# A token, attention and expert layer: attention's opening under the token phase, one layer norm shared with the experts, and tail tiles of 32 rows packed into one

## The chip, the cores and the metric

The kernel runs on one core of one Trainium2 chip. The metric is device time in microseconds (us), the median of three runs; lower is better. Engines are called PE (TensorE; PEld is its weight load), DVE (VectorE), ACT (ScalarE), POOL (GpSimd) and SP (SyncE, which here only issues DMAs).

## The reference, cut to what matters

```python
def tok(xyz, freq_bands, W):                 # 8 x 512 rows of 192 from 8 x 3 x 512 x 192
    xb = 2.0 * jnp.pi * xyz[..., None] * freq_bands            # 6 bands
    feat = jnp.concatenate([jnp.sin(xb), jnp.cos(xb)], axis=-1).reshape(b, n, -1)
    return jnp.einsum('bnf,of->bno', feat, W)
def attn(x, w_qkv, w_o):                     # 12 heads of 64
    q, k, v = (qkv[:, :, 0], qkv[:, :, 1], qkv[:, :, 2])       # qkv = x @ w_qkv
    attn = jax.nn.softmax(q @ k.T / sqrt(64), axis=-1)
    return (attn @ v) joined over heads @ w_o
def ffn(x, phi, w1, b1, w2, b2):             # 4 experts of 256 slots, hidden 768
    logits = jnp.einsum('bnd,esd->bnes', x, phi)
    dispatch = jax.nn.softmax(logits, axis=1)                  # over the 544 rows
    combine = softmax(logits over all 1024 slots)
    slots = jnp.einsum('bnd,bnes->besd', x, dispatch)
    h = jax.nn.gelu(slots @ w1 + b1);  y = h @ w2 + b2
    return jnp.einsum('besd,bnes->bnd', y, combine)
h = concatenate([tok(x), txt], axis=1)       # 8 batches of 512 + 32 = 544 rows, 192 wide
h = h + attn(layernorm(h));  h = h + ffn(layernorm(h))
```

## The kernel before

The 544 rows of a batch stand in five tiles: four of 128 rows and a tail of 32 (`TQ`). All of `h` for the eight batches stays in on-chip memory. Three phases follow each other, each a block of its own: every engine ends its part before the next block starts anywhere. Inside a block each engine runs its own program in a fixed order, and semaphores (wrapped in `Tally`) tie the programs together. Loops over batches (`Fori`) are rolled.

**Token phase** (`tok_phase`). Fifteen units a batch: DVE makes the turns, ACT the sines (L183 to L190), PE multiplies them with the weights (L228, 432 products a batch), ACT copies the sums to `h` (L199).

**Attention** (`attn_phase`). Products of full precision are made of rounded parts: a high part in the fast format (fp32r), written by ACT, and a low part, the difference, written by DVE. Before its loop the phase loads the weights of q, k and v into `stage` (the space of `prob`), splits them (ACT L617 and L619, DVE L706 and L708), clears padding on POOL (L518 to L530), takes the layer norm of batch 0 (`LayerNorm.whole`), turns it (TR steps, L739) and makes the first pair of heads' q and k (QK steps, L775). SP then stacks q and k by DMA (L496 to L505) for the products of scores. The order of the loop is a table by hand, `ATTN_STAGES`: for each head and engine a string of steps. S is a tile of scores (PE L786 and L787, DVE row maximum L677, ACT exponential L582). T turns the probabilities: T0 the tail's 32 columns of all tiles (L803, five transposes of 32 rows), T1 to T5 the others (L808, four transposes each); ACT writes the high part (L589), DVE the low part (L684). p or P is a tile of the product with the values (PE L820 with the high part, L822 with the low part, each for two halves of the rows); `at_v_s` holds the high and the low part of the values side by side, so that two products give all terms. Y is the output projection. E steps are extra work: in stage 0 they make the values (PE L761, ACT L568, DVE L663, one step for each tile), in stages 6 to 8 the layer norm of the next batch (at the last batch, of batch 0 again), in stages 10 and 11 its TR and QK. A slot of two PSUM buffers comes free only when its last reader is done (`wait_slot_free`), and the same holds for banks.

**Experts** (`ffn_phase`). The opening loads phi and w1 into the space of `logit` and `comb`, clears padding, takes the layer norm of batch 0, turns it, and splits phi and w1 (ACT L1065 to L1069, DVE L1140 to L1146), then clears rows of `logit` on DVE (L1150, L1151). The loop goes through `ffn_order()`: L (logits, L1240), LT (turned logits, DVE maximum L1181, ACT exponential L1091), DT (dispatch turned back; ACT high part L1100, DVE low part L1176), SL (slots = rows times dispatch, L1240: three products for each of five tiles, so 15, with 32 rows in the last three), CT (combine turned), H, Y and O. Four PSUM slots are taken in turn. After the last LT step ACT makes the five exponentials of combine (L1118).

The code of one SL step's products, and of the wait by which a slot comes free:

```python
for t, tq in enumerate(TQ):
    high = dispatch(t, u[2])
    parts += [(hn_h[0:tq, t, ds], high), (hn_l[0:tq, t, ds], high),
              (hn_h[0:tq, t, ds], dt_low[0:tq, t, :])]
...
tally.wait(pe, b, count - (tally.per if k < back else 0))
```

## Time and profile before

| what | us |
|---|---|
| median of three runs | 2633.57 (2631.47 to 2634.07) |
| the profiled execution, its own time | 2631.46 |
| its span, first to last instruction | 2629.7 |
| PE busy, weight loads busy | 2452.1 (93%), 2242.0 (85%) |
| DVE, ACT, POOL busy | 1772.1 (67%), 1475.7 (56%), 237.4 (9%) |
| PE's clock granted, mean | 0.985 of full speed |

A row of the timeline gives the start of a group of instructions of one line, its length, the engine, the line, the operation, output<-input, the shapes and their count; behind it, in brackets, the idle time of that engine just before and what ended it. A matmul row's length includes its way through the array, so that matmuls overlap: what one costs is the distance from its start to the next start. The time is that of the whole device program, so the span and some 2 us around it.

### The profile page before, as it was taken

How to read it: one execution, taken by the hardware profiler on the slowest of the kernel's cores; microseconds unless marked ns; L12 is line 12 of the kernel's file. 1: busy time of each engine (PE TensorE's matmuls, PEld its weight loads, DVE VectorE, ACT ScalarE, POOL GpSimd, SP SyncE). 2: the span in 40 equal slices, each digit the busy share in tenths (PEclk: the TensorE clock that was granted, in tenths of full speed). 3: DMA queues.
4: the chain of work that ended last, by engine and by line, in shares of the span. 5: the costliest groups of instructions: out<-in, count | busy, mean ns of one | idle time of the engine just before them, and what ended most of it. 6: DMA issues, size and time to landing. Idle time of an engine off the chain costs nothing. (4 is left out here: it accounts for less than half of the span.)

```text
span 2629.7 us, 50583 instructions
## 1 busy us (share of the span) xinstructions
PE 2452.1 (93%) x16424; PEld 2242.0 (85%) x16424; DVE 1772.1 (67%) x3347; ACT 1475.7 (56%) x3125; POOL 237.4 (9%) x371
## 2 busy tenths in 40 slices
PE   8999999977999989898998989989689999999999
PEld 8999999976888888787887888888668987898788
DVE  8988888845767767676676767767565345535543
ACT  4444444425767767676776767767554344435442
POOL 0000000010111111111011111111110001001100
PEclk9999999987999999999999999999899999999999
DMA  3000000012212222121222212222300000000000
GB/s 120 20 20 20 16 20 20 8 54 57 60 44 57 53 56 65 45 65 44 59 50 53 61 41 64 50 59 65 128 1 7 6 0 6 6 6 0 6 6 6
DMA packets 52332, 100.43 MB, mean 38 GB/s; under 512 B 9264, under 2 KB 13872, under 8 KB 50864
## 3 DMA queue, kind: packets, MB, share of 16 engines
q1 hardware_dynamic: 52144, 98.11, 14.5%
q8 instruction: 95, 1.56, 0.3%
q14 instruction: 93, 0.76, 0.1%
HBM read 26.49 MB, written 3.34 MB: 11 GB/s over the span
## 5 line engine op out<-in xcount | busy, mean ns | idle before, releaser
L228 PE MATMUL tok_acc<-tok_w,tok_feat 128*128 128x192 f32 x3456 | 565.1, 327 | 10.1 <-ACT tok_feat L183 10.1
L228 PEld LDWEIGHTS tok_acc<-tok_w,tok_feat 128*128 128x128 f32 x3456 | 563.6, 191 | 11.3 <-issue 10.1
L677 DVE TENSOR_REDUCE at_negmax<-at_slot 128x1 f32<-128x544 f32 (+1 forms) x480 | 341.9, 712 | 137.2 <-PE at_slot L787 132.8
L684 DVE TENSOR_TENSOR at_pt_l<-at_bank,at_pt_h 128x512 fp32r<-128x512 f32 (+3 forms) x672 | 363.8, 554 | 76.9 <-ACT at_pt_h L589 67.2
L582 ACT ACTIVATE at_prob<-at_slot,at_negmax 128x544 f32<-128x544 f32 (+1 forms) x480 | 341.0, 711 | 130.3 <-DVE at_negmax L677 129.2
L589 ACT ACTIVATE at_pt_h<-at_bank 128x512 fp32r<-128x512 f32 (+3 forms) x672 | 317.4, 488 | 108.0 <-PE at_bank L808 90.4
L808 PE MATMUL at_bank<-at_ident,at_prob 128*128 128x128 f32 (+1 forms) x1920 | 294.0, 275 | 36.2 <-DVE at_pt_l L684 35.3
L786 PE MATMUL at_slot<-at_k_s,at_q_s 128*128 128x272 f32 (+1 forms) x960 | 292.4, 323 | 25.2 <-issue 16.4
L808 PEld LDWEIGHTS at_bank<-at_ident,at_prob 128*128 128x128 f32 (+1 forms) x1920 | 205.3, 131 | 75.0 <-issue 64.2
L820 PE MATMUL at_o<-at_pt_h,at_v_s 128*128 128x272 f32 x960 | 264.9, 301 | 0.0
L544 POOL TENSOR_TENSOR h<-at_scaled,h 128x192 f32 (+1 forms) x288 | 162.7, 593 | 1122.1 <-ACT at_scaled L609 1122.1
L787 PE MATMUL at_slot<-at_k_z,at_q_s 128*128 128x272 f32 (+1 forms) x960 | 260.3, 290 | 0.0
L822 PE MATMUL at_o<-at_pt_l,at_v_s 128*128 128x272 f32 x960 | 251.7, 288 | 0.0
L183 ACT ACTIVATE tok_feat<-tok_turn 128x1024 f32<-128x1024 f32 x96 | 101.5, 1058 | 232.7 <-PE tok_acc L228 209.6
L786 PEld LDWEIGHTS at_slot<-at_k_s,at_q_s 128*128 128x128 f32 (+1 forms) x960 | 167.7, 175 | 48.2 <-issue 18.4
L156 DVE SCALAR_TENSOR_TENSOR tok_turn<-tok_x,tok_freq,tok_whole 128x512 f32<-128x512 f32 x240 | 169.7, 749 | 46.0 <-ACT tok_feat L186 25.0
L820 PEld LDWEIGHTS at_o<-at_pt_h,at_v_s 128*128 128x128 f32 x960 | 180.8, 188 | 2.8 <-DVE at_pt_l L684 1.7
L822 PEld LDWEIGHTS at_o<-at_pt_l,at_v_s 128*128 128x128 f32 x960 | 181.2, 189 | 0.0
L787 PEld LDWEIGHTS at_slot<-at_k_z,at_q_s 128*128 128x128 f32 (+1 forms) x960 | 168.3, 175 | 4.2
L836 PE MATMUL at_slot<-at_wo,at_o_s 128*128 128x192 f32 x768 | 142.9, 329 | 11.0 <-ACT at_o_s L593 6.4
L1210 DVE TENSOR_TENSOR ff_y<-ff_slot,ff_b 128x192 f32<-128x192 f32 x64 | 19.9, 352 | 173.2 <-PE ff_slot L1320 173.2
L836 PEld LDWEIGHTS at_slot<-at_wo,at_o_s 128*128 128x128 f32 x768 | 122.5, 190 | 16.4 <-issue 8.0
(177 smaller groups left out, 4457.5 us busy)
## 6 DMA issues: line engine op xcount, KB each, us to landing
at_k_s<-at_qk_h SPq DMA_DIRECT2D x196, 136.0 KB, 2.4
at_q_s<-at_qk_h SPq DMA_DIRECT2D x98, 136.0 KB, 2.3
at_q_s<-at_q_l SPq DMA_DIRECT2D x98, 136.0 KB, 2.4
at_k_z<-at_k_l SPq DMA_DIRECT2D x98, 136.0 KB, 2.4
tok_x<-in_x_dram SPq DMA_DIRECT2D x40, 256.0 KB, 2.7
tok_w<-in_w_tok_dram SPq DMA_DIRECT2D x4, 1152.0 KB, 9.6
out_dram<-h SPq DMA_DIRECT2D x8, 384.0 KB, 2.7
at_prob<-in_w_qkv_dram SPq DMA_DIRECT2D x2, 1152.0 KB, 6.3
```

The costliest lines, as they stand in the source:

```text
L156: dve.scalar_tensor_tensor(turn[:, s, jj, :], x[:, c, :], freq[:, j:j + 1], whole[:, jj, :], ALU.mult, ALU.subtract).then_inc(turn_ok.sem, 1)
L228: last = pe.matmul(acc[t][:, 0:D], feat[:, s, kind, jj, t * P:(t + 1) * P], w[:, k, :], start=(k == 0), stop=(k == NKU - 1))
L582: act.activation(prob[0:tq, n % 2, i, :].rearrange("p (a n) -> p a n", a=2), slot_view(slot_of[step], tq, HALF), ACT.Exp, bias=negmax[0:tq ...
L589: last = act.activation(dst, src, ACT.Copy)
L677: dve.tensor_reduce(negmax[0:tq, n, i:i + 1], slot_view(slot_of[step], tq, HALF), AXXY, ALU.max, negate=True).then_inc(max_ok.sem, 1)
L684: last = dve.tensor_tensor(dst, src, high.bitcast(F32), ALU.subtract)
L786: pe.matmul(slot[0:tq, a, 0:HALF], q_s[:, par, e, q], k_s[:, par, e, k], start=True, stop=False)
L787: last = pe.matmul(slot[0:tq, a, 0:HALF], q_s[:, par, e, q], k_z[:, par, e, k], start=False, stop=True)
L808: last = pe.transpose(bank[0:kw, t * P:(t + 1) * P], prob[:, n % 2, t, (i - 1) * P:(i - 1) * P + kw], ident[:, :])
L820: pe.matmul(o_ps[:, a, 0:HALF], v_s[:, t, n, :], pt_h[:, t, q], start=(t == 0), stop=False)
L822: last = pe.matmul(o_ps[:, a, 0:HALF], v_s[:, t, n, :], pt_l[:, t, q], start=False, stop=(t == NTILE - 1))
L836: last = pe.matmul(dst, o_s[:, rows], wo[:, n, :], start=True, stop=True)
```

## The change

Five things are done.

1. `ident`, the layer norm's buffers and `hn` are made once (`Rows`) and serve attention and experts. The experts' opening takes no layer norm of its own: the one that attention's last batch makes for batch 0 is used.
2. Attention's opening moves into the token phase (`Lead`). SP loads the weights there through one buffer, one half after the other; ACT makes the high parts between units of the last batch; POOL makes the low parts; the last batch is taken out of the loop on PE, and ten transposes of the layer norm of batch 0 stand before its last unit.
3. The values' tail: probabilities' high part stands in rows 0 to 31 and the low part in rows 32 to 63 of one tile, and the values' tail is written twice, in both groups of rows, by ACT and DVE. One product for each half takes the place of two. T0's transposes take all 128 rows and 128 columns (rows above 32 are zeros, later ones write over what is not wanted).
4. The slots' tail: high, high and low of dispatch stand in three groups of 32 rows, against high, low and high of the rows; one product over 96 rows takes the place of three. ACT writes one more copy of the tail in each DT tail step and in L of the tail.
5. Clearing of padding: attention's on POOL at its start, in a new order; the experts' `logit` and `comb` on POOL after the split of w1.

```diff
+            sp.dma_start(stage[:, :], w0_d).then_inc(lead.w_in[0], 16)
...
+            sp.wait_ge(lead.w_lo, 1)
+            sp.dma_start(stage[:, :], w1_d).then_inc(lead.w_in[1], 16)
...
+            pool.wait_ge(lead.w_hi, 1)
+            pool.tensor_tensor(lead.w0l[:, :], stage[:, :], lead.w0h[:, :].bitcast(F32),
+                               ALU.subtract).then_inc(lead.w_lo, 1)
+            pool.wait_ge(lead.w_hi, 2)
+            pool.tensor_tensor(lead.w1l[:, :], stage[:, :], lead.w1h[:, :].bitcast(F32),
+                               ALU.subtract).then_inc(lead.w_lo, 1)
+            ln.scale(pool, -1)
...
+            dve.wait_ge(rows.ident_ok, 5)
+            dve.wait_ge(txt_in, 16)
+            acc_out.wait(dve, 0, 4)
+            ln.whole(dve, -1, 0)
...
-            units(NB - 1, range(2, NU))
+            act.wait_ge(lead.w_in[0], 16)
+            act.activation(lead.w0h[:, :], stage[:, :], ACT.Copy).then_inc(lead.w_hi, 1)
+            units(NB - 1, range(2, 8))
+            act.wait_ge(lead.w_in[1], 16)
+            act.activation(lead.w1h[:, :], stage[:, :], ACT.Copy).then_inc(lead.w_hi, 1)
+            units(NB - 1, range(8, NU))
...
+                    if final and u == NU - 2:
+                        lead_rows()
...
-                        for a in range(2):
+                        for a, rows in ((a, rows) for rows in v_rows(t) for a in range(2)):
                             src = v_halves(t)[a][0:TQ[t], 0:6 * HD].rearrange("p (h n) -> p h n", n=HD)
-                            last = act.activation(v_s[0:TQ[t], t, 6 * a:6 * a + 6, 0:HD], src, ACT.Copy)
+                            last = act.activation(v_s[rows, t, 6 * a:6 * a + 6, 0:HD], src, ACT.Copy)
...
-                                last = pe.transpose(bank[0:kw, t * NT:(t + 1) * NT],
-                                                    prob[0:NT, n % 2, 4, t * P:t * P + kw], ident[0:NT, 0:NT])
+                                last = pe.transpose(bank[0:kw, t * NT:t * NT + P],
+                                                    prob[:, n % 2, 4, t * P:t * P + kw], ident[:, :])
...
-                            pe.matmul(o_ps[:, a, 0:HALF], v_s[:, t, n, :], pt_h[:, t, q],
-                                      start=(t == 0), stop=False)
-                            last = pe.matmul(o_ps[:, a, 0:HALF], v_s[:, t, n, :], pt_l[:, t, q],
-                                             start=False, stop=(t == NTILE - 1))
+                            last = pe.matmul(o_ps[:, a, 0:HALF], v_s[:, t, n, :], pt_h[:, t, q],
+                                             start=(t == 0), stop=(t == NTILE - 1))
+                            if t < NTILE - 1:
+                                last = pe.matmul(o_ps[:, a, 0:HALF], v_s[:, t, n, :], pt_l[:, t, q],
+                                                 start=False, stop=False)
...
-            ln.scale(pool, -1)
+            pool.wait_ge(w1_in, 32)
+            pool.wait_ge(w_lo, 4)
+            pool.memset(logit[:, NTILE - 1, :], 0.0).then_inc(w_lo, 1)
+            pool.memset(comb[:, NTILE - 1, :], 0.0).then_inc(w_lo, 1)
...
+                            if t == NTILE - 1:
+                                act.activation(hn_h[2 * NT:3 * NT, t, :], hn[0:NT, t, :], ACT.Copy)
                             act.activation(hn_h[0:tq, t, :], hn[0:tq, t, :], ACT.Copy).then_inc(hn_high.sem, 1)
...
+                        if t == NTILE - 1:
+                            act.activation(dt_low[NT:2 * NT, t, :], slot(u)[0:NT, 0:HS], ACT.Copy)
                         act.activation(dispatch(t, a), slot(u)[0:TQ[t], 0:HS],
                                        ACT.Copy).then_inc(dt_out.sem, 1)
...
-            dve.wait_ge(const_ok, 8)
-            ln.whole(dve, -1, 0)
+            dve.wait_ge(const_ok, 2)
...
-                        for t, tq in enumerate(TQ):
+                        for t in range(NTILE - 1):
                             high = dispatch(t, u[2])
-                            parts += [(hn_h[0:tq, t, ds], high), (hn_l[0:tq, t, ds], high),
-                                      (hn_h[0:tq, t, ds], dt_low[0:tq, t, :])]
+                            parts += [(hn_h[:, t, ds], high), (hn_l[:, t, ds], high),
+                                      (hn_h[:, t, ds], dt_low[:, t, :])]
+                        parts.append((hn_h[0:3 * NT, NTILE - 1, ds], dt_low[0:3 * NT, NTILE - 1, :]))
```

Three places show the order of instructions. First PE, from the token phase's last units into attention's opening; of the kernel before:

```order
L228 MATMUL tok_acc<-tok_w,tok_feat 128x192 x7
L215 REGISTER_ALU
L215 COMPARE_AND_BRANCH
L74 UNCONDITIONAL_BRANCH
L714 UNCONDITIONAL_BRANCH [waits barrier_Pool_Activation_PE_DVE_SP_release]
L739 MATMUL at_slot<-at_ident,at_hn 128x128 [waits at_ln_hn,at_ident_ok,at_zero_ok]
L739 MATMUL at_slot<-at_ident,at_hn 128x128 x4
L739 MATMUL at_slot<-at_ident,at_hn 128x128 [waits at_tr_l,at_ln_hn]
L739 MATMUL at_slot<-at_ident,at_hn 128x128 x4
L775 MATMUL at_slot<-at_x0h,at_w0h 128x272 [waits at_tr_l,at_w_lo]
```

and of the change:

```order
L304 MATMUL at_slot<-ident,hn 128x128 [waits at_ln_hn]
L304 MATMUL at_slot<-ident,hn 128x128 x9
L321 MATMUL tok_acc<-tok_w,tok_feat 128x192 [waits tok_feat_ok]
L321 MATMUL tok_acc<-tok_w,tok_feat 128x192 x7
L115 UNCONDITIONAL_BRANCH
L778 UNCONDITIONAL_BRANCH [waits barrier_Pool_Activation_PE_DVE_SP_release]
L835 MATMUL at_slot<-at_x0h,at_w0h 128x272 [waits at_tr_l,at_w_lo]
```

The transposes stand ahead of the last eight token products, and the first product of q and k is the first instruction behind the barrier.

Second ACT, the end of attention's stage 0, where the values' tail is copied; of the kernel before:

```order
L568 ACTIVATE at_v_s<-at_o 32x6x64 [waits at_v_full]
L568 ACTIVATE at_v_s<-at_o 32x6x64
L62 REGISTER_ALU
L582 ACTIVATE at_prob,at_rowsum<-at_slot,at_negmax 32x544 [waits at_max_ok]
L62 REGISTER_ALU
L582 ACTIVATE at_prob,at_rowsum<-at_slot,at_negmax 128x544 [waits at_max_ok]
```

and of the change:

```order
L649 ACTIVATE at_v_s<-at_o 32x6x64 [waits at_v_full]
L649 ACTIVATE at_v_s<-at_o 32x6x64 x3
L63 REGISTER_ALU
L663 ACTIVATE at_prob,at_rowsum<-at_slot,at_negmax 32x544 [waits at_max_ok]
L63 REGISTER_ALU
L663 ACTIVATE at_prob,at_rowsum<-at_slot,at_negmax 128x544 [waits at_max_ok]
```

Two more copies stand ahead of the exponentials; DVE's order grows in the same way, four subtractions for two ahead of the next row maximum.

Third PE, the end of an SL step of the experts and what follows; of the kernel before:

```order
L1240 MATMUL ff_slot<-ff_rows_or_low,ff_hn_h 128x512
L1240 MATMUL ff_slot<-ff_dt,ff_hn_h 128x512
L1240 MATMUL ff_slot<-ff_dt,ff_hn_l 128x512
L1240 MATMUL ff_slot<-ff_rows_or_low,ff_hn_h 128x512
L1283 MATMUL ff_slot<-ff_ident,ff_comb 128x128 [waits ff_ct_out,ff_comb_ok]
```

and of the change, where the next rows are the next SL step:

```order
L1294 MATMUL ff_slot<-ff_dt,ff_hn_h 128x512
L1294 MATMUL ff_slot<-ff_dt,ff_hn_l 128x512
L1294 MATMUL ff_slot<-ff_rows_or_low,ff_hn_h 128x512 x2
L1294 MATMUL ff_slot<-ff_dt,ff_hn_h 128x512 [waits ff_disp_exp,ff_dt_low_out,ff_hn_low]
```

The tail's three products are one, the second of the "x2".

## Rows read from the trace of the kernel before

**Rows 1.** Two loops: busy PE, PEld, DVE, ACT, POOL; granted clock; DMA share, GB/s
```profile
612.80:1884.50 1271.70, 1179.75 (x8640) 1069.82 (x8640) 901.57 (x1792) 911.39 (x2215) 174.12 (x304) 0.99 0.23 54
1933.50:2629.70 696.20, 673.08 (x4178) 582.44 (x4178) 326.44 (x741) 292.32 (x617) 51.21 (x39) 1.00 0.02 5
```

**Rows 2.** Waits, PE in attention's loop: who for whom, us in total, times, longest
```profile
PE at_bank L808 <- DVE at_pt_l L684: 35.3, 104, 1.0
```

**Rows 3.** Timeline, end of the token phase to attention's first scores
```profile
569.71 5.53 PE L228 MATMUL tok_acc<-tok_w,tok_feat 128*128 128x192 f32 x33
...
592.64 2.12 ACT L617 ACTIVATE at_w0h<-at_prob 128x2304 fp32r<-128x2304 f32 x1
...
599.88 0.59 PE L775 MATMUL at_slot<-at_x0h,at_w0h 128*128 128x272 f32 x1 [7.79 <-DVE at_w1l L708]
...
606.19 0.43 PE L775 MATMUL at_slot<-at_x1s,at_w1l 128*128 128x272 f32 x1
...
612.77 0.59 PE L786 MATMUL at_slot<-at_k_s,at_q_s 128*128 128x272 f32 x1 [6.16 <-DMA at_k_z<-at_k_l]
```

**Rows 4.** Timeline, PE within a head of attention: scores, T0, T1, scores
```profile
641.56 0.29 PE L786 MATMUL at_slot<-at_k_s,at_q_s 128*128 128x272 f32 x1
641.69 0.29 PE L787 MATMUL at_slot<-at_k_z,at_q_s 128*128 128x272 f32 x1
641.91 0.46 PE L803 MATMUL at_bank<-at_ident,at_prob 32*128 32x32 f32 x5
642.30 0.66 PE L808 MATMUL at_bank<-at_ident,at_prob 128*128 128x128 f32 x4
642.71 0.37 PE L786 MATMUL at_slot<-at_k_s,at_q_s 128*128 128x272 f32 x1
```

**Rows 5.** POOL by shapes in the whole trace: its add of two operands in attention
```profile
L544 POOL TENSOR_TENSOR h<-at_scaled,h 128x192 f32 x192 | 110.1, 595 | 1122.1 <-ACT at_scaled L609 1122.1
```

**Rows 6.** Timeline, DVE's scaling of one dispatch tile at two places of a batch
```profile
2012.34 0.50 DVE L965 TENSOR_SCALAR ff_disp<-ff_disp,ff_rd 128x544 f32<-128x544 f32 x1
...
2024.42 0.98 DVE L965 TENSOR_SCALAR ff_disp<-ff_disp,ff_rd 128x544 f32<-128x544 f32 x1
```

**Rows 7.** DMA view and timeline of the experts' opening (KB, us to landing)
```profile
ff_comb<-in_w1b_dram SPq DMA_DIRECT2D x1, 1536.0 KB, 11.2
...
1885.86 0.43 SPq L1015 DMA_DIRECT2D ff_comb<-in_w1b_dram  x1
...
1897.56 2.75 ACT L1068 ACTIVATE ff_w0h<-ff_logit 128x3072 fp32r<-128x3072 f32 x1
```

**Rows 8.** Timeline, the values' tail at the end of stage 0
```profile
1104.05 0.85 ACT L568 ACTIVATE at_v_s<-at_o 32x384 fp32r<-32x384 f32 x2 [1.37 <-PE at_o L761]
1104.81 0.69 ACT L582 ACTIVATE at_prob<-at_slot,at_negmax 32x544 f32<-32x544 f32 x1
1104.94 1.01 DVE L663 TENSOR_TENSOR at_v_s<-at_o,at_v_s 32x384 fp32r<-32x384 f32 x2 [0.58 <-ACT at_v_s L568]
1105.88 0.70 DVE L677 TENSOR_REDUCE at_negmax<-at_slot 128x1 f32<-128x544 f32 x1
```

**Rows 9.** Timeline, PE in SL steps: around the three products of 32 rows
```profile
2025.42 0.39 PE L1240 MATMUL ff_slot<-ff_rows_or_low,ff_hn_h 128*128 128x512 f32 x1
2025.74 0.49 PE L1240 MATMUL ff_slot<-ff_dt,ff_hn_h 32*128 32x512 f32 x1
...
2026.62 0.50 PE L1240 MATMUL ff_slot<-ff_dt,ff_hn_h 128*128 128x512 f32 x1
2026.96 0.40 PE L1240 MATMUL ff_slot<-ff_dt,ff_hn_l 128*128 128x512 f32 x1
2027.20 0.39 PE L1240 MATMUL ff_slot<-ff_rows_or_low,ff_hn_h 128*128 128x512 f32 x1
```

**Rows 10.** Timeline, ACT's copies of turned dispatch, halves 0 and 1
```profile
2019.46 0.59 ACT L1100 ACTIVATE ff_dt<-ff_slot 32x512 fp32r<-32x512 f32 x1 [0.22 <-PE ff_slot L1292]
...
2031.19 1.58 ACT L1100 ACTIVATE ff_dt<-ff_slot 128x512 fp32r<-128x512 f32 x3 [0.76 <-PE ff_slot L1292]
```

More of the change, by code:

```diff
@@ L41 @@
 NP = NH // 2
+W3 = 3 * NH * HD
 NE, NS, FH = 4, 256, 768
@@ L207, in _ @@
                 copy_out(b)
-            units(NB - 1, range(2, NU))
+            act.wait_ge(lead.w_in[0], 16)
[4 more added lines that the diff above has]
+            units(NB - 1, range(8, NU))
+            for m in range(2):
+                act.wait_ge(lead.pro_full, m + 1)
+                act.activation((lead.x1s if m else lead.x0h)[:, :], lead.flat(m)[:, 0:N],
+                               ACT.Copy).then_inc(lead.tr_h.sem, 1)
             copy_out(NB - 1)
@@ L214, in _, with lead_rows, batch @@
             acc_ok.start(pe)
-            with pe.Fori(0, NB) as b:
+            def lead_rows():
+                ln.hn_ok.wait(pe, -1, NTILE)
+                for m in range(2):
+                    for t in range(NTILE):
+                        last = pe.transpose(lead.flat(m)[:, t * P:(t + 1) * P], rows.hn[:, t, m * P:(m + 1) * P],
+                                            rows.ident[:, :])
+                    last.then_inc(lead.pro_full, 1)
+            def batch(b, final=False):
                 k = 0
@@ L234, in _ @@
                     last.then_inc(feat_used.sem, 1)
+                    if final and u == NU - 2:
+                        lead_rows()
+            pe.wait_ge(rows.ident_ok, 5)
+            with pe.Fori(0, NB - 1) as b:
+                batch(b)
+            batch(NB - 1, True)
 def rows_of(h, batch, t, c0=0, c1=D):
@@ L728, in run @@
                             wait_slot_free(pe, b, slot_of[step])
-                        elif PRO.index(step) == 1:
-                            tr_l.wait(pe, b, 1)
                         elif PRO.index(step) == 3:
```

198 lines of the change are left out of this document (99 added, 99 removed).

## The prediction

> **What bounds the kernel now.** I began with the page's busy shares and read the windows by stage next. In both loops PE is busy for over nine tenths of the time at full clock (0.99 and 1.00), DVE and ACT for about seven tenths in attention and under half with the experts [rows 1]. So PE's order of work sets the time, wherever it does not stand for another engine. The view of waits says where it stands in attention: most for T transposes that wait until DVE has emptied a bank, 35.3 us in 104 places, none over 1.0 us [rows 2]. A saving on PE passes on in full unless it falls between a step and a wait which another engine's row of work sets. The timeline of the openings comes third: PE's last token group ends at 569.71 + 5.53 = 575.24, and the first product of scores starts at 612.77 [rows 3]: 37.5 us in which PE does two QK steps and ten transposes. Single rows of the timeline then give each price.
>
> **1. Attention's opening.** The token phase gets ten transposes on PE. Four take 642.71 - 642.30 = 0.41 [rows 4], so ten take 1.0, all on the path, since PE has no gap there. What hides the rest: ACT's two weight copies of 2.12 [rows 3] stand at points where ACT has given PE two units ahead; POOL's two subtractions of 2304 columns take, by its add of 192 columns in 0.595 [rows 5], some 7.1 us each, and POOL has nothing else there; the layer norm on DVE comes behind its last unit, three units ahead of PE. If that cover were gone, the last unit would wait, and rival D prices it. The weights' second DMA waits on SP for POOL's first subtraction, with nothing behind it but the phase's end, 35 us later. PE then ends at 576.2; between PE's end and POOL's first instruction behind the barrier stood 0.6, so the first QK product starts at about 577.1. From there to the scores it was 612.77 - 599.88 = 12.89 [rows 3]: two QK steps at half clock (599.88 to 606.19 with DVE's turn between them), then ACT's copy and ten DMAs of stacking by SP. At full clock ten products take 10 x 0.13 [rows 4] instead of some 2.3, twice, so the stretch is 10.9. Scores start at 588.0, a gain of 24.8. If the clock has fallen all the same, it is 22.8. POOL's clearing and the output weights' DMA have eleven us until 588, so both are free. I take **-24.5**.
>
> **2. The experts' opening.** The layer norm goes, but ACT's split of w1 needs w1's second DMA, issued at 1885.86, early in the phase, and landing 11.2 later, at 1897.1; ACT started the split at 1897.56 [rows 7]. So 0.5 is gained there and no more. Behind the split, ACT's first step in the loop waits for the clearing of `logit`; it goes from DVE to POOL and brings a second clearing with it. No row prices that; between +1 and -1 I take -0.3, for an instruction less ahead of DVE's first maximum. **-0.8**.
>
> **3. One product less for each half of a head.** A product of 272 columns follows the other after 0.13 [rows 4] (0.125 from row to row over many, which I use). 2 x 96 heads x 0.125 = 24.0. Where they stood ACT and DVE are waiting for PE, so nearly all passes. Bounds 12 and 24; I take 0.9 of it, **-21.5**.
>
> **4. The values' tail.** ACT makes two copies more, 0.38 each (from 1104.05 to the exponential at 1104.81 for two), DVE two subtractions more, 0.47 each (1104.94 to 1105.88) [rows 8]. Queued behind ACT's copies is the exponential for which PE's next QK step waits; behind DVE's subtractions is the maximum of the next scores, then its exponential, and PE's second S step of head 1 waits for that slot. The two delays stand in series: 0.76 + 0.94 = 1.70 a batch, **+13.6** for eight. Bounds: 0, if the engines have slack that I don't see, and 16.
>
> **5. Padded T0.** Before: from the last product of scores at 641.69 to T0 at 641.91 is 0.22 against 0.13, so 0.09 lost on entering; T0 itself is 0.39 to T1 [rows 4]. Now five transposes of full size, 0.10 each by T1's four, and no loss: 0.51 against 0.48. Padding adds work and takes away two changes of shape. The copies by ACT see the result 0.1 later. **+3** over 96 heads; no row shows transposes that write over each other, so the bounds are -5 and +12.
>
> The rows show that loss at each change between full rows and 32 rows: with the experts 0.32 from 2025.42 to 2025.74, and 0.34 from 2026.62 to 2026.96, against 0.24 behind it [rows 9]. The Trainium skill, "TensorEngine Tiling (Array Packing)", section "Tiling Modes", says that changing the tiling mode drains TensorE, which these rows agree with; it lists 128, 64 and 32 rows as modes and none of 96, by which the packed product would run with the full array and pay no drain.
>
> **6. The slots' tail.** From 2025.42 to 2026.62 is 1.20 and the next distance 0.34 [rows 9]; with one product of full cost it would be 2 x 0.235 and 0.235, so 0.83 less an SL step. No row has 96 rows; if it pays the change of shape in both directions, 0.5. By the rows of 128 x 272 and 128 x 512, which pay nothing, I take 0.83. Four SL steps a batch, but not all pass. Added: ACT's copy of the tail in L (0.1 late for PE) and in DT half 0, 0.5 [rows 10], which delays the maximum and exponential of LT4, for whose slot the first SL waits: +0.6 in all. The first two SL give 1.66 back, but ACT then runs without a gap through four exponentials and five of combine to its copies of DT half 1 at 2031.19 [rows 10], where it waited only 0.76; with the extra copy there, the third SL starts just 0.5 earlier. The last two give 1.66 in full. Together -2.2 a batch, **-17.5**. Bounds -11 (change of shape paid, more lost to ACT) and -26.
>
> Sum: -24.5 - 0.8 - 21.5 + 13.6 + 3 - 17.5 = **-47.7** against the profiled execution (2631.46, span 2629.7), so 2583.8; the median of the runs is 2.1 higher, and 2633.6 - 47.7 = **2586**.
>
> **Rivals.** A difference of 0.2% (5.3 us) is about what measurement can tell from none.
> - A, the tail copies find slack: then 4 is near 0, and item 3 gives all: 2586 - 13.6 - 2.5 = 2570. For it speaks that ACT and DVE are busy for 7 tenths only; against it that both stand directly ahead of what PE waits for [rows 8]. 0.17.
> - B, 96 rows pay the change of shape and the padded T0 costs its upper bound: +6.5 and +9, 2602. For it: no row of either shape. 0.16.
> - C, item 3 is hidden: DVE's emptying of banks [rows 2] sets the rhythm of a head, and a shorter P step only lengthens the wait: 2586 + 21.5 = 2607. Against it: 35 us of waits in 1271 are few. 0.08.
> - D, POOL's long subtractions hold up DVE in the last token batch: one scaling took 0.50 or 0.98 on DVE, both beside a long POOL instruction [rows 6]. If DVE ran at half speed beside both subtractions (14.2 us), 7 us would be lost on it, and if none of DVE's three units of lead hid that, the layer norm would come late and PE with it: 2593, and 2600 if DVE stood still. The Trainium skill, "GPSIMD Engine Reference", section "Specifications", says that the two share their way to on-chip memory, in contention when DVE reads two inputs or uses a two-port mode; that speaks against moving the subtractions beside DVE's work. 0.04.
> - E, slower than before: transposes of T0 that write over each other's columns in one bank are made to wait for each other. Four transposes last 0.66 together with starts 0.10 apart [rows 4], so one lasts about 0.35; five in a row would take 1.75 instead of 0.5, in 96 heads +120: 2586 + 120 = 2706. It decides from 0.5 us a head on. Against it: accumulating products write the same columns at 0.13 [rows 4]. 0.03.
> - F, the opening is not moved in effect: attention's first products still wait for something made late (the clearing, or the layer norm in POOL's queue behind both subtractions), and half of item 1 is lost: 2598. 0.03.
>
> **How the numbers follow.** My forecast has 0.49. The range 2569 to 2607 holds it with its bounds, A, B, D, F and most of C, and leaves out E and the tails of the bounds, under 2 in 10. Only E is slower by over 0.2%; nothing stands near no change but bad sums of bounds. Faster 0.96, same 0.01, slower 0.03.
>
> **What would show it.** In the profile after: the first product of scores near 588 and PE busy to 576; ACT's split of w1 by the experts at the landing of its DMA, not before; 0.125 between the only product of the values' tail and what follows; behind the four tail copies PE's waits longer by 1.7 in sum; T0 to T1 at 0.5 and no gap ahead of T0; about 0.24 before and behind the product of 96 rows; the third SL step 0.5 and H 2.2 earlier in a batch of the experts. I am wrong if attention's loop as a whole is not some 5 us shorter, or an experts' batch not about 2 us shorter.

## The result, and the profile after

| | before | after |
|---|---|---|
| median of the runs | 2633.82 (2631.47 to 2635.02, 4 runs) | 2595.05 (2593.96 to 2595.98, 4 runs) |
| span of the profiled execution | 2629.7 | 2592.2 |

The ratio is 0.9852 with a 95% interval of 0.9839 to 0.9864: faster by 38.8 us, where 47.7 was forecast. The 2595.05 lies in the range of 2569 to 2607. The spans differ by 37.5, and the two traces divide it so:

| stretch | before | after | difference | forecast |
|---|---|---|---|---|
| start of the span to attention's first scores (item 1) | 612.77 | 588.90 | -23.9 | -24.5 |
| from there to attention's last Y step, which starts at 1881.44 and 1854.29 (items 3, 4, 5) | 1268.67 | 1265.39 | -3.3 | -4.9 |
| from there to the end (items 2 and 6) | 748.26 | 737.91 | -10.3 | -18.3 |

**The opening.** The timeline of the changed kernel, with the same columns as [rows 3]:

```profile
566.58 2.65 DVE L382 TENSOR_SCALAR hn<-h,ln_mv,ln_rstd 128x192 f32<-128x192 f32 x10 [1.79 <-POOL ln_rstd L376]
...
572.53 1.25 PE L304 MATMUL at_slot<-ident,hn 128*128 128x128 f32 x10
573.63 2.77 PE L321 MATMUL tok_acc<-tok_w,tok_feat 128*128 128x192 f32 x16
577.82 0.36 PE L835 MATMUL at_slot<-at_x0h,at_w0h 128*128 128x272 f32 x1 [1.43 <-PEq L115]
...
588.90 0.60 PE L846 MATMUL at_slot<-at_k_s,at_q_s 128*128 128x272 f32 x1 [6.60 <-DMA at_k_z<-at_k_l]
```

The layer norm is done at 569.2, three us before PE's ten transposes, and these take 1.10 from their start to the next. PE ends the token phase at 576.40, crosses the barrier in 1.4 and reaches the scores 11.1 behind the first QK product. Each forecast figure is met within a us (576.2, 577.1, 10.9, 588.0).

POOL's subtractions did hold up DVE. Beside the first one (5.42 us), two instructions of DVE that take 1.41 took 6.32:

```profile
507.47 5.42 POOL L182 TENSOR_TENSOR at_w0l<-at_stage,at_w0h 128x2304 fp32r<-128x2304 f32 x1 [505.66 <-ACT at_w0h L284]
```

```profile
507.12 6.32 DVE L220 SCALAR_TENSOR_TENSOR tok_turn<-tok_x,tok_freq,tok_whole 128x512 f32<-128x512 f32 x2
...
516.35 1.41 DVE L220 SCALAR_TENSOR_TENSOR tok_turn<-tok_x,tok_freq,tok_whole 128x512 f32<-128x512 f32 x2
```

Beside the second (5.98 us, from 535.33) two that take 0.88 took 5.79. So DVE lost 4.9 us each time, nearly the whole length of POOL's instruction. It made up for this later: PE's 447 products from 499.69 to the ten transposes follow each other without a gap.

**The loops.** The two windows that answer to [rows 1], and the waits of PE in attention's loop that answer to [rows 2]:

```profile
588.90:1854.29 1265.39, 1165.22 (x8446) 1068.70 (x8447) 929.77 (x1806) 914.95 (x2228) 172.55 (x301) 0.99 0.23 55
1905.00:2592.20 687.20, 650.85 (x4120) 576.75 (x4119) 331.69 (x745) 303.46 (x641) 51.11 (x39) 1.00 0.02 5
```

```profile
PE at_bank L868 <- DVE at_pt_h L755: 24.4, 65, 0.6
PE at_slot L835 <- ACT at_prob L663: 21.9, 16, 2.1
PE at_bank L868 <- DVE at_pt_l L755: 16.1, 48, 0.8
```

PE is still the bound. But it waits on DVE for banks 40.5 us (24.4 + 16.1) where it was 35.3, and its longest wait on ACT ahead of a QK step is 2.1 us.

**A head of attention.** PE's timeline, to be set beside [rows 4]:

```profile
1002.91 0.29 PE L847 MATMUL at_slot<-at_k_z,at_q_s 128*128 128x272 f32 x1
1003.04 0.71 PE L863 MATMUL at_bank<-ident,at_prob 128*128 128x128 f32 x5
1003.58 0.60 PE L868 MATMUL at_bank<-ident,at_prob 128*128 128x128 f32 x4
...
1003.93 0.37 PE L846 MATMUL at_slot<-at_k_s,at_q_s 128*128 128x272 f32 x1
```

The gap ahead of T0 is gone (0.13), and T0 takes 0.54. From the last product of scores to the next scores behind T1 it is 1.02, exactly as before (642.71 - 641.69). From T0 to T0, over ten of a batch's eleven distances, the mean batch is 116.70 long and was 118.60.

**The start of a batch.** ACT, DVE and PE at the values' tail, to be set beside [rows 8]:

```profile
1079.35 1.71 ACT L649 ACTIVATE at_v_s<-at_o 32x384 fp32r<-32x384 f32 x4 [1.37 <-PE at_o L821]
...
1081.09 0.70 ACT L663 ACTIVATE at_prob<-at_slot,at_negmax 32x544 f32<-32x544 f32 x1
```

```profile
1081.09 2.03 DVE L734 TENSOR_TENSOR at_v_s<-at_o,at_v_s 32x384 fp32r<-32x384 f32 x4 [1.44 <-ACT at_v_s L649]
1083.16 0.72 DVE L748 TENSOR_REDUCE at_negmax<-at_slot 128x1 f32<-128x544 f32 x1
```

```profile
1081.93 0.39 PE L835 MATMUL at_slot<-at_x0h,at_w0h 128*128 128x272 f32 x1 [2.12 <-ACT at_prob L663]
```

From ACT's first tail copy to the exponential it is now 1.74 and was 0.76; DVE's subtractions take 2.07 to the next maximum and took 0.94. The two delays are 0.98 and 1.13, in sum 2.1 against the 1.70 of item 4. PE stands for the first ahead of this QK step, 2.12 where it was 1.12, and for the second at its next scores. The stretch from the first values step to the second T0 of a batch is 27.64 in the mean of eight batches and was 26.03.

Part of that is the clock. The windows of this stretch (from 4 us ahead of it) in two batches; the third number from the end is the granted clock:

```profile
1378.54:1409.39 30.85, 25.26 (x170) 22.67 (x169) 19.38 (x35) 19.72 (x46) 1.67 (x3) 1.00 0.21 48
1061.58:1094.18 32.60, 27.78 (x169) 25.28 (x168) 19.52 (x35) 19.53 (x46) 1.67 (x3) 0.90 0.20 46
```

In the first batch the clock stayed full and the stretch is 30.85 - 4 = 26.85; before, two such batches had 24.8, so the copies cost 2.0 net of the product that is saved there. (Two more batches at full clock had 25.7 before; PE waits in them for a stacking DMA, 0.66 and 0.50, ahead of a product of scores.) In the second batch shown PE ran at the lower level (1.2 GHz) for some 6.5 of the 32.6 us, and the stretch is 1.75 longer. Experiment 3 takes this apart.

**The slots.** PE around the packed product, and at the third SL step of a batch; then ACT and DVE ahead of that step. They answer to [rows 9] and [rows 10].

```profile
2173.57 0.63 PE L1294 MATMUL ff_slot<-ff_rows_or_low,ff_hn_h 128*128 128x512 f32 x2
2173.80 0.40 PE L1294 MATMUL ff_slot<-ff_rows_or_low,ff_hn_h 96*128 96x512 f32 x1
2174.04 0.39 PE L1294 MATMUL ff_slot<-ff_dt,ff_hn_h 128*128 128x512 f32 x1
...
2182.91 0.47 PE L1294 MATMUL ff_slot<-ff_dt,ff_hn_h 128*128 128x512 f32 x1 [0.30 <-DVE ff_rows_or_low L1231]
```

```profile
2178.39 0.18 ACT L1175 ACTIVATION_READ_ACCUMULATOR ff_comb<-ff_logit,ff_nmc 32x1 f32 x1
2178.49 1.52 ACT L1157 ACTIVATE ff_dt<-ff_slot 128x512 fp32r<-128x512 f32 x3
...
2180.71 0.59 ACT L1156 ACTIVATE ff_rows_or_low<-ff_slot 32x512 fp32r<-32x512 f32 x1 [0.23 <-PE ff_slot L1346]
2181.31 0.59 ACT L1157 ACTIVATE ff_rows_or_low<-ff_slot 32x512 fp32r<-32x512 f32 x1
```

```profile
2181.93 0.68 DVE L1231 TENSOR_TENSOR ff_rows_or_low<-ff_slot,ff_rows_or_low 32x512 fp32r<-32x512 f32 x1 [0.36 <-ACT ff_rows_or_low L1157]
```

The product of 96 rows costs 0.24 and nothing on either side (0.23 before it): it pays no change of shape. ACT's row has no idle time between the exponentials of `comb` and the copies of DT half 1, so the second tail copy (0.59) comes in full ahead of DVE's last subtraction, and PE waits 0.30 for it.

**The experts' opening.** SP, ACT and DVE, to be set beside [rows 7]:

```profile
1858.70 0.43 SPq L1073 DMA_DIRECT2D ff_comb<-in_w1b_dram  x1
```

```profile
1870.77 2.77 ACT L1121 ACTIVATE ff_w0h<-ff_logit 128x3072 fp32r<-128x3072 f32 x1 [6.36 <-DMA ff_comb<-in_w1b_dram]
```

```profile
1876.22 3.36 DVE L1200 TENSOR_TENSOR ff_w0l<-ff_logit,ff_w0h 128x3072 fp32r<-128x3072 f32 x1 [9.30 <-ACT ff_w1s L1122]
...
1883.00 0.69 DVE L1215 TENSOR_REDUCE ff_nmh<-ff_slot 128x1 f32<-128x512 f32 x1
```

The copy waits for the landing of the second DMA, as forecast, 12.1 behind its issue.

### The profile page after: what moved, and what is told of

It reads as the page before. It is cut to its first block and busy times, and to the rows that moved or that the text cites. A ratio compares the mean times of both kernels' runs of the same rounds, so it can differ in the third digit from the quotient of the medians.

```text
span 2592.2 us, 50050 instructions
## 1 busy us (share of the span) xinstructions
PE 2411.2 (93%) x16168; PEld 2231.4 (86%) x16168; DVE 1803.4 (70%) x3339; ACT 1491.3 (58%) x3165; POOL 248.2 (10%) x368
## 5 line engine op out<-in xcount | busy, mean ns | idle before, releaser
L321 PEld LDWEIGHTS tok_acc<-tok_w,tok_feat 128*128 128x128 f32 x3456 | 563.7, 191 | 11.3 <-issue 10.3
L868 PE MATMUL at_bank<-ident,at_prob 128*128 128x128 f32 (+1 forms) x1920 | 292.8, 275 | 45.2 <-DVE at_pt_h L755 24.4
L755 DVE TENSOR_TENSOR at_pt_l<-at_bank,at_pt_h 128x512 fp32r<-128x512 f32 (+1 forms) x480 | 290.2, 605 | 51.7 <-ACT at_pt_h L670 44.4
L846 PE MATMUL at_slot<-at_k_s,at_q_s 128*128 128x272 f32 (+1 forms) x960 | 291.9, 323 | 25.2 <-issue 15.5
L868 PEld LDWEIGHTS at_bank<-ident,at_prob 128*128 128x128 f32 (+1 forms) x1920 | 208.1, 132 | 89.7 <-issue 80.7
L880 PE MATMUL at_o<-at_pt_h,at_v_s 128*128 128x272 f32 x960 | 253.0, 301 | 0.0
L846 PEld LDWEIGHTS at_slot<-at_k_s,at_q_s 128*128 128x128 f32 (+1 forms) x960 | 168.2, 175 | 44.6 <-issue 17.5
L883 PE MATMUL at_o<-at_pt_l,at_v_s 128*128 128x272 f32 x768 | 202.2, 288 | 0.0
L880 PEld LDWEIGHTS at_o<-at_pt_h,at_v_s 128*128 128x128 f32 x960 | 174.7, 188 | 2.9 <-DVE at_pt_h L755 1.7
L897 PE MATMUL at_slot<-at_wo,at_o_s 128*128 128x192 f32 x768 | 142.9, 329 | 11.1 <-ACT at_o_s L674 6.4
L883 PEld LDWEIGHTS at_o<-at_pt_l,at_v_s 128*128 128x128 f32 x768 | 145.0, 189 | 0.0
L1168 ACT ACTIVATE ff_hid<-ff_slot,ff_b 128x256 f32<-128x256 f32 x192 | 73.5, 481 | 111.0 <-PE ff_slot L1294 111.0
```

The costliest lines, as they stand in the source:

```text
L321: last = pe.matmul(acc[t][:, 0:D], feat[:, s, kind, jj, t * P:(t + 1) * P], w[:, k, :], start=(k == 0), stop=(k == NKU - 1))
L755: last = dve.tensor_tensor(dst, src, high.bitcast(F32), ALU.subtract)
L846: pe.matmul(slot[0:tq, a, 0:HALF], q_s[:, par, e, q], k_s[:, par, e, k], start=True, stop=False)
L868: last = pe.transpose(bank[0:kw, t * P:(t + 1) * P], prob[:, n % 2, t, (i - 1) * P:(i - 1) * P + kw], ident[:, :])
L880: last = pe.matmul(o_ps[:, a, 0:HALF], v_s[:, t, n, :], pt_h[:, t, q], start=(t == 0), stop=(t == NTILE - 1))
L883: last = pe.matmul(o_ps[:, a, 0:HALF], v_s[:, t, n, :], pt_l[:, t, q], start=False, stop=False)
```

## The experiments

Eleven kernels, in three groups; within a group they ran on one chip with the kernel before, whose median was 2636.53, 2636.67 and 2637.36 there. All are edits of the changed kernel, and the differences below are taken against its 2595.05, which was timed beside a kernel before of 2633.82. Taken by the ratios instead, every difference lies 1.5 to 4 us lower (the 13.1 of experiment 3 becomes 11.6, the 11.6 gained in experiment 2 becomes 13.7); no verdict below hangs on that. Kernels of one group are compared with each other directly. Against the kernel before the ratios were:

| kernel | median us | ratio (95%) |
|---|---|---|
| T0 as before | 2608.11 | 0.9896 (0.9881 to 0.9912) |
| values' tail as before | 2592.81 | 0.9837 (0.9823 to 0.9850) |
| no doubled copies of the values | 2583.50 | 0.9800 (0.9787 to 0.9814) |
| slots' tail as before | 2605.91 | 0.9885 (0.9869 to 0.9902) |
| values' tail doubled by DMA | 2583.85 | 0.9802 (0.9789 to 0.9816) |
| slots' tail doubled by DMA | 2588.66 | 0.9822 (0.9808 to 0.9835) |
| experts' weights apart | 2588.76 | 0.9821 (0.9808 to 0.9834) |
| no doubled copies, T0 as before | 2581.82 | 0.9796 (0.9782 to 0.9809) |
| three edits together | 2570.80 | 0.9745 (0.9732 to 0.9759) |
| the same, T0 as before | 2569.78 | 0.9743 (0.9729 to 0.9756) |
| late wait alone | 2596.18 | 0.9845 (0.9832 to 0.9859) |

### 1. The values' tail as before

```
-  return [slice(0, P)] if t < NTILE - 1 else [slice(0, NT), slice(NT, 2 * NT)]
+  return [slice(0, P)] if t < NTILE - 1 else [slice(0, NT)]
...
-  tail = pt_h[NT:2 * NT] if low else pt_h[0:NT]
+  tail = dst[0:NT]
...
-  if t < NTILE - 1:
-      last = pe.matmul(o_ps[:, a, 0:HALF], v_s[:, t, n, :], pt_l[:, t, q],
+  last = pe.matmul(o_ps[:, a, 0:HALF], v_s[:, t, n, :], pt_l[:, t, q],
```

> The changed kernel with the values' tail as before: two products, no copies doubled, the low tail in its own buffer. By the prediction's items 3 and 4 (-21.5 and +13.6) it comes to 2603. By rival A (the copies find slack) 2617. By rival C (the product was hidden) 2582. From the two traces, which show -16.2 in the heads and +12.8 around the values' steps, 2598.5, with under 2 us to either side.

2592.81 (2592.54 to 2593.99): 2.2 faster than with the packed tail (by the ratios 3.9). Items 3 and 4 together gained nothing; I had them at -7.9, and even my reading of the traces behind the result was off by 6, since the clock has its share in it. The stretch from the first values step to the second T0 is 25.48 in the mean, against 27.64 packed, so 17.3 go there in eight batches; the ten distances between T0 steps are 118.44, against 116.70, so 13.9 come back; the rest is at the batches' ends.

### 2. Without the doubled copies, and with a DMA in their place

```
-  return [slice(0, P)] if t < NTILE - 1 else [slice(0, NT), slice(NT, 2 * NT)]
+  return [slice(0, P)] if t < NTILE - 1 else [slice(0, NT)]
```

> The changed kernel without the doubled copies and subtractions of the values' tail; the packed product then leaves out the low part of the tail's probabilities. By item 4 it gains 13.6: 2581.5, and the stretch from the values' first step to the second T0 is 1.7 us shorter a batch. By rival A nothing changes: 2595, and the stretch keeps its length. If the longer stretch came from the clock alone, the gain is also near nothing.

2583.50 (2582.60 to 2584.81): 11.6 gained, near item 4's 13.6, and the stretch is 25.90 (-1.74). Rival A falls. This kernel leaves out the low part of the tail's probabilities, so it serves the timing alone. In the one batch whose clock stayed full the stretch is 24.86, against 26.85 with the copies, so 2.0 a batch or 16 in all at equal clock; the measured gain is smaller, since the clock falls at the first values step in six batches here and in two of the changed kernel (experiment 3):

```profile
1686.48:1715.34 28.86, 24.99 (x171) 22.64 (x169) 18.29 (x33) 18.76 (x44) 1.67 (x3) 1.00 0.22 51
```

Between experiment 1 and this one the difference in PE's loop is the product that is saved: 2592.81 to 2583.50 is 9.3, where item 3 had 21.5 of at most 24. The distances between T0 steps show one part of the loss. Ten of twelve heads stand in them, where the product is worth 20.0 at most in eight batches, and they are shorter by 13.9 (118.44 and 116.70), so 6 us turn into waits. The view of waits for itself does not give that number, since idle times below 0.15 us are left out of it. First the kernel with two products, then the one with one:

```profile
PE at_bank L869 <- DVE at_pt_l L756: 34.0, 104, 0.9
PE at_slot L836 <- ACT at_prob L664: 20.0, 40, 1.1
```

```profile
PE at_bank L868 <- DVE at_pt_h L755: 24.6, 64, 0.6
...
PE at_bank L868 <- DVE at_pt_l L755: 16.3, 48, 0.8
PE at_slot L835 <- ACT at_prob L663: 13.9, 16, 1.1
```

Waits on DVE for a bank grow by 6.9 (34.0 to 40.9), those on ACT ahead of QK steps shrink by 6.1. Rival C was right for a part of the saving. The other part of the loss is in the stretch at the values' steps, 25.90 against 25.48, so 3.4 us in eight batches: a batch at full clock is no shorter with one product than with two (24.86 against 24.74 to 24.91), and the clock falls in six batches against three.

A complete kernel with the same time makes the second copy of the tail in one DMA of 192 KB, ahead of the stacking on SP's queue:

```
+  v_l.wait(sp, b, NTILE)
+  sp.dma_start(v_s[NT:2 * NT, NTILE - 1, :, :].bitcast(F32),
+               v_s[0:NT, NTILE - 1, :, :].bitcast(F32)).then_inc(v_twice.sem, 16)
...
+  if (n, t) == (0, NTILE - 1):
+      v_twice.wait(pe, b, 16)
```

> The changed kernel (2595.1), in which one DMA on SP's queue doubles the values' tail in on-chip memory behind the fifth subtraction, in place of ACT's two copies and DVE's two subtractions; PE waits for it ahead of the first head's packed product. If the doubled copies' delay to the exponentials and to PE is what the run without them gained, this gives that time, 2583.5. If the DMA at the head of SP's queue holds back the stacking of the next pair, up to 2595; if PE waits for its landing (2.4 us for a stacking DMA of 136 KB), at most 1 us a batch is lost, 2591.

2583.85 (2582.01 to 2584.51). The DMA lands 2.6 us after its issue and nobody is seen waiting for it; PE's wait ahead of the QK step is 1.13 again. It is not free, though. It stands at the head of SP's queue until DVE's fifth subtraction, so the stacking of the next pair is issued behind it, and in every batch PE then waits for that stacking, 0.31 to 0.33 and in the first batch 0.66; without the copies it never does at this place:

```profile
1084.66 0.39 PE L851 MATMUL at_slot<-at_k_s,at_q_s 128*128 128x272 f32 x1 [0.31 <-DMA at_k_z<-at_k_l]
```

From a batch's first T0 to its second it is 10.1 in place of 9.5, so 0.6 a batch, nearly 5 in all. The times are equal all the same because the clock falls at the first values step in three batches here and in six without the copies, which weighs about as much (experiment 3). The second possibility of the expectation, a delay of the stacking, thus came true in part.

### 3. T0 as before

```
-  last = pe.transpose(bank[0:kw, t * NT:t * NT + P],
-                      prob[:, n % 2, 4, t * P:t * P + kw], ident[:, :])
+  last = pe.transpose(bank[0:kw, t * NT:(t + 1) * NT],
+                      prob[0:NT, n % 2, 4, t * P:t * P + kw], ident[0:NT, 0:NT])
```

> The changed kernel (2595.1) with T0's five transposes as before, 32 rows by 32 columns. By the prediction's item 5 padding costs 3, so 2592; by rival B it costs 12 and this gives 2583; if padding is a gain (its lower bound), 2600. From the two traces: the way from the last product of scores ahead of T0 to the first behind T1 is 1.02 us before and after, so I now expect no difference over 1 us.

2608.11 (2605.12 to 2611.07). That is 13 slower, and I had expected nothing. The heads do not show it: 116.84 a batch against 116.70. The stretch behind the values' first step does: 28.89 against 27.64. In six of the eight batches the granted clock of its window is 0.80 to 0.85, as here:

```profile
1383.60:1417.09 33.49, 28.71 (x170) 26.53 (x168) 19.61 (x35) 19.60 (x46) 1.67 (x3) 0.85 0.19 44
```

Windows of 1.5 us show where. First this kernel, from PE's wait behind the doubled copies on, then the changed kernel at the same place of a batch:

```profile
1401.60:1403.10 1.50, 0.24 (x2) 0.01 (x1) 0.07 (x1) 1.47 (x4) 0.00 (x0) 1.00 0.00 0
...
1404.60:1406.10 1.50, 1.50 (x13) 1.25 (x11) 1.28 (x3) 0.16 (x1) 0.00 (x0) 0.67 0.00 0
1406.10:1407.60 1.50, 0.99 (x6) 0.83 (x6) 0.31 (x1) 1.38 (x5) 0.00 (x0) 0.50 0.00 0
1407.60:1409.10 1.50, 1.50 (x9) 1.50 (x8) 1.39 (x4) 0.13 (x1) 0.00 (x0) 0.50 0.46 103
1409.10:1410.60 1.50, 1.50 (x9) 1.48 (x8) 1.32 (x4) 1.16 (x3) 0.00 (x0) 0.50 0.96 220
1410.60:1412.10 1.50, 1.50 (x10) 1.50 (x10) 1.06 (x3) 1.29 (x3) 0.00 (x0) 0.56 0.94 218
```

```profile
1079.58:1081.08 1.50, 0.23 (x2) 0.01 (x1) 0.07 (x1) 1.47 (x4) 0.00 (x0) 1.00 0.14 33
...
1082.58:1084.08 1.50, 1.50 (x11) 1.50 (x11) 1.27 (x3) 0.16 (x1) 0.00 (x0) 0.69 0.00 0
1084.08:1085.58 1.50, 1.39 (x6) 0.91 (x5) 0.31 (x1) 1.37 (x5) 0.00 (x0) 0.50 0.00 0
1085.58:1087.08 1.50, 1.50 (x11) 1.49 (x9) 1.39 (x4) 0.24 (x1) 0.00 (x0) 0.67 0.44 100
```

PE waits long for ACT, and about 1 us into its next work the clock falls to half. With the padded T0 it is back after 3.4 us (twice 1.5 x (0.31 + 0.50 + 0.33)); with the plain T0 the half clock lasts 6.8. PE has less to do there with the plain T0 (0.99 busy in the fourth window, against 1.39); that this is why the half clock lasts longer is not shown. The Trainium skill, "TensorE: Matmul & The Clock Gate", section "Part 1: The HAM clock gate (the "warmup" mystery)", says that the throttled clock is the default and that activity lifts it; these windows agree, with 0.50 and 1.00 as the two levels.

This fall is not the only one. Another stands at a batch's first values step, from 1.4 us ahead of it to 1.0 behind it, and lasts 3.4 us; PE waits there too, ahead of the new batch's first scores (in the change 15.5 us in seven batches, the longest 2.7). Batches 2 to 8 of the traces, the stretch in us:

| kernel | batches with a fall at the values' first step | batches with a fall behind the wait for ACT | stretch without the first fall | with it |
|---|---|---|---|---|
| before | 3 | 0 | 24.83 to 25.74 | 26.37 |
| values' tail as before | 3 | 0 | 24.74 to 24.91 | 26.28 to 26.30 |
| no doubled copies | 6 | 0 | 24.86 | 25.60 to 26.26 |
| no doubled copies, T0 as before | 7 | 0 | | 25.95 to 26.34 |
| values' tail doubled by DMA | 3 | 0 | 25.28 to 25.72 | 26.19 to 26.78 |
| the change | 2 | 6 (3.4 us each) | 26.80 to 27.21 | 28.51, 28.60 |
| T0 as before | 6 | 6 (one of 3.4, five of 6.8 us) | 26.95 | 28.22; 29.20 to 29.64 |

So the fall behind the wait comes only with the doubled copies. Of 3.4 us it costs next to nothing (the batch of the change without it has 26.86); of 6.8 us it costs 1.0 to 1.4 (28.22 against the rest of the last row). A fall at the values' first step costs 1.0 to 1.6, whatever the kernel (the last column against the one before it, in the mean). The plain T0's stretch is 10 us longer in eight batches, and by these numbers, as an estimate, about half is the longer fall behind the wait in five batches, and about half the fall at the values' first step, which stands in four batches more.

The same edit without the doubled copies:

> As the kernel without the values' doubled copies (2583.5), with T0's five transposes of 32 by 32 as before. The plain T0 alone cost 13 us, all of it around the values' steps, where the granted clock was 0.85 in five batches against 0.90 to 1.00 with the padded T0, and nothing in the heads' steps (116.84 against 116.70 a batch). If it cost time only where PE had waited long for ACT just before (2.12 us, by the doubled copies), it costs under 2 us here: 2584. If the plain T0 costs 13 by itself: 2596.

2581.82 (2581.61 to 2584.24), against 2583.50 with the padded T0 (by the ratios 1.1 less): the plain T0 costs nothing there. So its 13 us are not T0's own. The longer fall behind the wait needs the doubled copies. For the other half this is not shown, since falls at the values' first step come in kernels without the copies as well. They belong to the kernel and not to one execution (the mean granted clock is 0.978 to 0.981 in all five runs of the plain T0, 0.985 to 0.987 in the four runs of the change), but what decides in which batches the clock falls stays open.

### 4. The slots' tail as before, with DMAs, and with a late wait

The packing undone: three products of 32 rows in each SL step, `dispatch`, `hn_l` and `dt_low` as before, without ACT's two extra copies.

```
-  parts.append((hn_h[0:3 * NT, NTILE - 1, ds], dt_low[0:3 * NT, NTILE - 1, :]))
+  parts += [(hn_h[0:tq, t, ds], high), (hn_l[0:tq, t, ds], high),
+            (hn_h[0:tq, t, ds], dt_low[0:tq, t, :])]
```

> The changed kernel with the slots' tail as before: three products of 32 rows in each SL step, no extra copies by ACT. By item 6 (-17.5) it comes to 2612.5. From the traces, in which an experts' batch is 1.27 shorter, 2605. If the 32-row products' drain was no part of it (0.47 saved by a step and all of it lost to ACT), 2597.

2605.91 (2604.88 to 2607.00): item 6 is worth 10.9, not 17.5. An experts' batch is 89.26 there, as in the kernel before (89.24), and 87.97 in the changed kernel: 1.29 a batch.

Then ACT's extra copies made by DMA, and the wait for the tail put ahead of the last product:

```
+  def again(b, src, dst, tally, count):
+      tally.wait(sp, b, count)
+      sp.dma_start(dst.bitcast(F32), src.bitcast(F32)).then_inc(twice.sem, 16)
...
+  again(b, hn_h[0:NT, t, :], hn_h[2 * NT:3 * NT, t, :], hn_high, NTILE)
+  for a in range(2):
+      again(b, dt_low[0:NT, t, :], dt_low[NT:2 * NT, t, :], dt_out, nth[("DT", t, a)])
...
-  act.activation(hn_h[2 * NT:3 * NT, t, :], hn[0:NT, t, :], ACT.Copy)
-  act.activation(dt_low[NT:2 * NT, t, :], slot(u)[0:NT, 0:HS], ACT.Copy)
...
-  dt_low_out.wait(pe, b, nth[("DT", NTILE - 1, u[2])])
+  dt_low_out.wait(pe, b, nth[("DT", NTILE - 2, u[2])])
```

> The changed kernel, in which three DMAs a batch on SP's queue make the slots' tail's second copies in place of ACT, and PE waits for the tail only ahead of the 13th product of an SL step. If ACT's row of exponentials and copies is what took item 6's last part (third SL 0.27 later in a batch than before where 0.5 earlier was forecast), a batch is 0.7 to 1.0 shorter: 2587 to 2589.5. If DVE's row or the CT steps set the third SL instead: 2594 to 2595. If landing is late for the 13th product: slower than 2595.

2588.66 (2588.55 to 2590.49), and 87.10 a batch: 0.87 shorter, within what was expected. ACT's copies of half 1, with one tail copy left:

```profile
2179.10 0.59 ACT L1164 ACTIVATE ff_rows_or_low<-ff_slot 32x512 fp32r<-32x512 f32 x1 [0.22 <-PE ff_slot L1353]
```

The late wait by itself, with ACT's copies kept:

> The changed kernel with only the wait of an SL step for the tail's low part moved to its 13th product; ACT still makes the extra copies. The trace has 0.30 us of wait ahead of the third SL step, so 2.4 in all: 2592.7. If the third step then waits for the CT steps, between 2592.7 and 2595. If all of the 6.4 came from this wait and nothing from ACT's copies: 2588.7.

2596.18 (2595.24 to 2597.49) and 87.96 a batch: nothing. The 0.30 ahead of the third SL step was not to be had in this way; where it goes was not followed further. So the 0.87 comes with ACT's copies gone; whether it needs the late wait beside that was not tried. With both, the first SL step is 0.26 later in a batch than before the change, and the third 0.59 earlier.

### 5. A semaphore for each half of the experts' weights

```
-  sp.dma_start(stage_w1, w1b_d).then_inc(w1_in, 16)
+  sp.dma_start(stage_w1, w1b_d).then_inc(w1b_in, 16)
...
-  act.wait_ge(w1_in, 32)
+  act.wait_ge(w1_in, 16)
   act.activation(w0h[:, :, :].rearrange("p e m -> p (e m)"), stage_w0, ACT.Copy).then_inc(w_hi, 1)
+  act.wait_ge(w1b_in, 16)
...
-  dve.wait_ge(w_hi, 4)
+  dve.wait_ge(w_hi, 3)
```

> The changed kernel with a semaphore of its own for each half of the experts' first weights: ACT starts its copy of the first half at that half's landing (8.8 us after its issue, not 12.0 after the second's), DVE its subtraction behind it. ACT's copy then starts at 1867.0 in place of 1870.7, its second at the landing of the second half, and DVE ends 1876.9 in place of 1883.0: 6 us less in all, 2589. If the first step of scores waits for something else: 2595.

2588.76 (2587.81 to 2590.74). Its phase starts at 1860.17, and DVE's first maximum at 1879.56, 19.39 later; in the changed kernel these are 1857.37 and 1883.00, 25.63 apart. ACT and DVE:

```profile
1869.62 2.76 ACT L1124 ACTIVATE ff_w0h<-ff_logit 128x3072 fp32r<-128x3072 f32 x1 [2.38 <-DMA ff_logit<-in_w1a_dram]
1873.38 2.77 ACT L1126 ACTIVATE ff_w1s<-ff_comb 128x3072 fp32r<-128x3072 f32 x1 [1.00 <-DMA ff_comb<-in_w1b_dram]
```

```profile
1872.41 3.36 DVE L1204 TENSOR_TENSOR ff_w0l<-ff_logit,ff_w0h 128x3072 fp32r<-128x3072 f32 x1 [2.67 <-ACT ff_w0h L1124]
```

DVE's subtraction of the first half now runs beside ACT's copy of the second.

### 6. The three edits together

The values' tail by DMA, the slots' tail by DMAs with the late wait, and the weights apart:

> The three edits together: values' tail doubled by a DMA, slots' tail doubled by DMAs with the late wait, the experts' weights on two semaphores. Alone they gained 11.3, 6.4 and 6.3 on 2595.1, in three different stretches, so the sum is 2571.1. If the earlier end of the experts' weights and the slots' edit gain the same time twice, 2575.

2570.80 (2568.91 to 2571.33), ratio 0.9745 to the kernel before: the three gains add up, 24.3 against 23.9 as the sum of the three. This beats both kernels. And with T0 as before:

> The same with T0's transposes of 32 by 32 as before. Without the doubled copies on ACT the plain T0 was 1.7 faster, within what the runs scatter, so 2569 to 2571. If it costs the 13 us that it cost beside the doubled copies: 2584.

2569.78 (2568.79 to 2571.52), not to be told apart from it. With the long wait gone, the form of T0 makes no difference that these runs can tell.

## Why the prediction was right, point by point

**Direction and range** were right, and three fifths of the gain is item 1, which was right within a us. The forecast promised 9 us too much, and that is the balance of larger errors, with some luck in it: the terms as measured below come to 34 (23.9 + 0.2 + 9.3 - 11.6 + 1.1 + 10.9), and the other 4 to 5 us of the 38.8 belong to no item. They show in the kernel with the values' tail as before, whose work in attention's loop differs from the kernel before in T0 alone: its stretch at the values' steps is 25.48 and was 26.03, so 4.4 in eight batches. Half of that is the first batch (25.81 against 28.07; the clock is full again 2.3 us behind its first values step, and was 5.0 behind it), and in the kernel before PE waits in three batches for a stacking DMA (0.71, 0.66, 0.50), here in none. Why these waits are gone was not followed. By its own signs of being wrong the prediction stands less well: attention's loop is 3.3 shorter where some 5 were asked, an experts' batch 1.27 where about 2 were.

- **Item 1**, -24.5: measured -23.9. The layer norm came three us ahead of PE, and PE ends at 576.40 against 576.2. Rival F falls. Of rival D the first half came true, and in its stronger form: DVE all but stood still beside both subtractions, 9.8 us in sum. Its second half did not: DVE's lead hid all of it from PE. The subtractions themselves took 5.42 and 5.98, not 7.1.
- **Item 2**, -0.8: from the phase's start to the experts' first output step it is 1.42 shorter, of which 1.27 is the first batch's own, so -0.2.
- **Item 3**, -21.5: the step that failed is the 0.9 "where they stood ACT and DVE are waiting for PE, so nearly all passes". 9.3 was measured, with the copies left out on both sides. In the heads 6 of 20 us turned into waits; one of the ten distances between T0 steps, the ninth, gains nothing. At the values' steps the clock fell in three batches more than without the saved product; at 1.0 to 1.5 us each, an estimate from the table of experiment 3, the saving at equal clock is 12 to 14.
- **Item 4**, +13.6: mechanism right, 11.6 measured by leaving the copies out and 11.2 by moving them to a DMA. In a batch at full clock they cost 2.0 and not 1.7, since two copies more took 0.98 and not 0.76, two subtractions 1.13 and not 0.94; that 11.6 came out and not 16 is the clock's doing, which fell in four batches more without them.
- **Items 3 and 4 together**, -7.9: +2.2, which the scatter between groups can cover. For this kernel the packing of the values' tail was not worth its copies.
- **Item 5**, +3: on the way through T0 and T1 1.02 before and after, and 1.1 us gained in the heads of all batches; in the medians the plain T0 is 1.0 to 1.7 faster where no copies are doubled, within the scatter. The overlapping transposes follow each other at 0.11, so rival E falls. Beside the doubled copies the plain T0 cost 13 by the clock, a coupling that no term of the sum had.
- **Item 6**, -17.5: 10.9. Two steps were mis-sized. The four SL steps without the 32-row products gained 0.73, 0.87, 0.75 and 0.74, not 0.83 each: the 0.34 behind a step's first product becomes 0.23 only where a step follows another directly; behind transposes it is 0.30 to 0.32 in both kernels. And ACT's delay cost more: the first SL step comes 0.79 late against 0.6, the third 0.27 late against 0.5 early. That the second part sits in ACT's copies is shown by experiment 4, with the late wait in both kernels (87.96 and 87.10 a batch). The product of 96 rows was priced right (0.24), and rival B falls with that.

## What to carry to other kernels

When work is packed for the engine that is the bound, ask which engine makes the second copy: here ACT's and DVE's copies stood ahead of what the bound waited for, and ate the whole gain of the values' packing and a third of the slots'. DMAs within on-chip memory did the same work for less (0.6 us a batch in place of 2.0 at the values), and what was left of the price came from the place of the DMA in its queue, ahead of transfers that PE needed. A saving on the bound passes on only as far as no other engine's row sets the next step; look at the distances between equal steps, since a list of waits leaves out the short ones. And count the clock's falls of two kernels before you read the difference of their times: here four falls more or less weighed 5 us, as much as half of an item.
